# Long attention: three rotating banks for the pieces of the maxima, and the maxima turned by one 64-row product

### Which function is being tuned?

```
q_r = jnp.einsum('bshq,hqr->bhsr', q_big, W_qr)
k_r = jnp.einsum('bld,hdr->bhlr', kv_rope, W_kr)
scores = jnp.einsum('bhsr,bhlr->bhsl', q_r, k_r)
attn = jax.nn.softmax(scores, axis=-1)
ctx_c = jnp.einsum('bhsl,bld->bhsd', attn, kv_rope)
```

### What does the change do?

The pieces rotate over three banks (5, 6, 7) and no longer over two (6, 7). Bank 5 had been kept for the row sums and the turned maxima; the row sums now use bank 6 and the turned maxima bank 7, each between two pieces of the cycle, with waits for this. The places of the seven pieces in a round go from (0, 0, 6, 8, 10, 14, 16) to (0, 4, 8, 8, 9, 14, 16), where place p is ahead of part p of the 16. The negated maxima lie as 64 rows by 14 columns (in a tile 64 x 128 in float32r, the other columns zero) and not 128 x 7, and are turned by one product with a 64 x 64 identity in float32r; VectorE makes them with two reductions of 64 partitions each. The copy and the DMAs to the shift rows follow the new layout. The first batch goes the same way.

```diff
-        WEIGHED, SUMMED = 4, 5
+        WEIGHED, MAXIMA, LAST_SUMMED, SUMMED, TURNED = 4, 5, 5, 6, 7
-        PLACES = (0, 0, 6, 8, 10, 14, 16)
+        PLACES = (0, 4, 8, 8, 9, 14, 16)
+        SHARED = 2 * NT + 2
...
-                    for e, at, tiles, a, z in ((0, 0, (0, 3), 0, 128), (0, 384, (3, 4), 0, 64),
-                                               (1, 0, (3, 4), 64, 128), (1, 64, (4, NT), 0, 128)):
...
+                    for e, odd, t, side in ((0, 0, 0, 0), (0, 1, 0, 1), (1, 0, 3, 1), (1, 1, 4, 0)):
+                        n, row = 4 - odd, side * NT + t
+                        sp.dma_start(sh[64 * e:64 * e + 1, s, :].rearrange("o (g j) -> o g j", j=64)[:, odd::2, :].bitcast(FP32),
+                                     nmh[row:row + n, s, :].bitcast(FP32)).then_inc(m_in[s], 16)
...
-                    if not (known(b, 1) and n < 2):
-                        pe.wait_ge(mx_done, PIECES * b + n - 1)
-                    maxima(6 + (PIECES * s + n) % 2, s, n, half).then_inc(mx_ready, 1)
+                    pe.wait_ge(mx_done, PIECES * b + n - 2)
+                    if n == SHARED and not known(b, 2):
+                        pe.wait_ge(sm_done, b - 1)
+                    if n == TURNED - MAXIMA:
+                        pe.wait_ge(high_done, b)
+                    maxima(MAXIMA + n % 3, s, n, half).then_inc(mx_ready, 1)
...
                 def turn(s, b):
-                    pe.wait_ge(nm_ready, b + 1)
-                    if not known(b, 2):
-                        pe.wait_ge(sm_done, b - 1)
-                    pe.matmul(PS[SUMMED][0:NT, 0:128], nm[:, s % 2, :], G["ident"][:, :],
+                    pe.wait_ge(nm_ready, 2 * b + 2)
+                    pe.matmul(PS[TURNED][:, 0:64], nm[:, s % 2, :], eye[:, :],
                               start=True, stop=True).then_inc(nt_ready, 1)
...
                 def batch(s, b, left):
                     for i in range(UNITS // 4):
                         half = 0
+                        if i == 2 and left:
+                            turn((s + 1) % 4, b + 1)
...
                         if i == 0 and not known(b, 1):
                             pe.wait_ge(gathered, GATHERS * b)
-                            pe.wait_ge(high_done, b + 1)
+                            if left:
+                                pe.wait_ge(mx_done, PIECES * b + PIECES + SHARED - 2)
                             sums_by_quarters(acc[:, (s + 1) % 2])
-                        if i == 1 and left:
-                            turn((s + 1) % 4, b + 1)
...
-                    dve.tensor_reduce(nm[:, s % 2, :], top[:, s % 2], AX.X, ALU.max, negate=True).then_inc(nm_ready, 1)
+                    if not known(b, 2):
+                        dve.wait_ge(nt_ready, b - 1)
+                    for side in range(2):
+                        dve.tensor_reduce(nm[:, s % 2, NT * side:NT * side + NT], top[64 * side:64 * side + 64, s % 2],
+                                          AX.X, ALU.max, negate=True).then_inc(nm_ready, 1)
...
-                    act.activation(nmh[:, s % 2, :], PS[SUMMED][0:NT, 0:128],
+                    act.activation(nmh[:, s % 2, :], PS[TURNED][0:2 * NT, 0:64],
                                    ACT.Copy).then_inc(high_done, 1)
...
+                pool.memset(nm[:, :, :].bitcast(FP32), 0.0).then_inc(ones, 1)
+                pool.tensor_copy(eye[:, :], G["ident"][0:64, 0:64]).then_inc(ones, 1)
...
-            G["top"], G["nm"] = keep.sb("top", [128, 2, NT, NS]), keep.sb("nm", [128, 2, NT])
-            G["nmh"] = keep.sb("nmh", [NT, 2, 128], F32R)
+            G["top"], G["nm"] = keep.sb("top", [128, 2, NT, NS]), keep.sb("nm", [64, 2, 128], F32R)
+            G["nmh"], G["eye"] = keep.sb("nmh", [2 * NT, 2, 64], F32R), keep.sb("eye", [64, 64], F32R)
```

More of the change, by code:

```diff
@@ L1024, in attend_long @@
     with Stage(nc, f"att{l}") as st:
-        kh, q, top, nm, nmh = (G[n] for n in ("kh", "qt", "top", "nm", "nmh"))
+        kh, q, top, nm, nmh, eye = (G[n] for n in ("kh", "qt", "top", "nm", "nmh", "eye"))
         kl = st.sb("kl", [128, 2, L], F32R)
@@ L1105, in shifts @@
                     sp.wait_ge(high_done, b + 1)
-                    for e, at, tiles, a, z in ((0, 0, (0, 3), 0, 128), (0, 384, (3, 4), 0, 64),
-                                               (1, 0, (3, 4), 64, 128), (1, 64, (4, NT), 0, 128)):
-                        n = (tiles[1] - tiles[0]) * (z - a)
-                        sp.dma_start(sh[64 * e:64 * e + 1, s, at:at + n].rearrange("o (t p) -> o t p", p=z - a).bitcast(FP32),
-                                     nmh[tiles[0]:tiles[1], s, a:z].bitcast(FP32)).then_inc(m_in[s], 16)
+                    for e, odd, t, side in ((0, 0, 0, 0), (0, 1, 0, 1), (1, 0, 3, 1), (1, 1, 4, 0)):
+                        n, row = 4 - odd, side * NT + t
+                        sp.dma_start(sh[64 * e:64 * e + 1, s, :].rearrange("o (g j) -> o g j", j=64)[:, odd::2, :].bitcast(FP32),
+                                     nmh[row:row + n, s, :].bitcast(FP32)).then_inc(m_in[s], 16)
                 def sums(b):
@@ L1136, in _ @@
                 load_values(0)
-                sp.wait_ge(ones, 1)
+                sp.wait_ge(ones, 3)
                 shifts(0)
@@ L1221, in sums @@
                         for e in range(2):
-                            last = pe.matmul(PS[SUMMED][64 * e:64 * e + 64, 0:HALF], one[:, :], total[:, e, :],
+                            last = pe.matmul(PS[LAST_SUMMED][64 * e:64 * e + 64, 0:HALF], one[:, :], total[:, e, :],
                                              start=n == 0, stop=n == len(totals) - 1)
@@ L1238, in batch @@
                             pe.wait_ge(gathered, GATHERS * b)
-                            pe.wait_ge(high_done, b + 1)
+                            if left:
+                                pe.wait_ge(mx_done, PIECES * b + PIECES + SHARED - 2)
                             sums_by_quarters(acc[:, (s + 1) % 2])
-                        if i == 1 and left:
-                            turn((s + 1) % 4, b + 1)
+                pe.wait_ge(ones, 2)
                 pe.wait_ge(qk_in[0], 64 + (l - 1) * B // 4 * 64)
@@ L1258, in _ @@
                         maxima(half, 1, n, half)
-                pe.wait_ge(ones, 3)
+                pe.wait_ge(ones, 5)
                 emit(pe, batch)
@@ L1270, in tops @@
                     dve.wait_ge(mx_ready, PIECES * b + n + 1)
-                    dve.tensor_reduce(top[:, s % 2, n // NS, n % NS:n % NS + 1], PS[6 + (PIECES * s + n) % 2][:, 0:SB],
+                    dve.tensor_reduce(top[:, s % 2, n // NS, n % NS:n % NS + 1], PS[MAXIMA + n % 3][:, 0:SB],
                                       AX.X, ALU.max).then_inc(mx_done, 1)
@@ L1313, in _ @@
                     scored = PS.all[:, a:a + NS * 512].rearrange("p (c k) -> p c k", c=NS)[:, :, 0:SB]
-                    dve.tensor_reduce(nm[:, 0, t:t + 1], scored, AX.XY, ALU.max, negate=True).then_inc(mx_done, NS)
+                    dve.tensor_reduce(top[:, 0, t, 0:1], scored, AX.XY, ALU.max).then_inc(mx_done, NS)
                 dve.wait_ge(mx_done, PIECES)
-                dve.engine_nop().then_inc(nm_ready, 1)
+                dve.wait_ge(ones, 2)
+                for side in range(2):
+                    dve.tensor_reduce(nm[:, 0, NT * side:NT * side + NT], top[64 * side:64 * side + 64, 0, :, 0:1],
+                                      AX.X, ALU.max, negate=True).then_inc(nm_ready, 1)
                 for n in range(NT):
@@ L1321, in _ @@
                 dve.wait_ge(placed, B - 2)
-                dve.reciprocal(rsb[:, 1, :], PS[SUMMED][:, 0:HALF]).then_inc(last_inverted, 1)
+                dve.reciprocal(rsb[:, 1, :], PS[LAST_SUMMED][:, 0:HALF]).then_inc(last_inverted, 1)
                 dve.wait_ge(last_inverted, 1)
@@ L1363, in batch @@
                     for i in range(UNITS // 4):
+                        if i == 2 and left:
+                            high((s + 1) % 4, b + 1)
                         for u in range(4 * i, 4 * i + 4):
@@ L1367, in batch @@
                             row_sums(b - 1)
-                        if i == 1 and left:
-                            high((s + 1) % 4, b + 1)
                     if left:
@@ L1402, in place @@
                     pool.tensor_tensor(ctxT[:, :, b * S:b * S + S], c, r, ALU.mult).then_inc(placed, 1)
-                pool.wait_ge(ones, 3)
+                pool.wait_ge(ones, 5)
                 for b in range(B):
```

### What does the profiler show before the change?

The page is one execution under the profiler, slowest core; times in us unless marked ns, Lnnn a source line. Parts: engine busy times, 40 slices in busy tenths (PEclk is TensorE's granted clock), DMA queues, the critical chain, the costliest instruction groups (busy, mean ns, idle before and its releaser), DMA issues. The chain is left out here.

```text
span 2347.2 us, 38608 instructions
## 1 busy us (share of the span) xinstructions
PE 2203.3 (94%) x13814; PEld 1538.0 (66%) x13814; DVE 1476.7 (63%) x2468; ACT 950.1 (40%) x1433; POOL 1093.4 (47%) x612
## 2 busy tenths in 40 slices
PE   6768999999999998999999999898999999998998
PEld 4447998665555557666555555897655555577997
DVE  2775444577777757787777775412777777744444
ACT  2442443434455442113544454112354455424443
POOL 0330332047777760563777777101177777722332
PEclk9878999999999999999999999898999999998999
DMA  4472732474555513226455451384845446303332
GB/s 83 131 249 84 224 116 81 114 174 99 136 116 116 121 30 126 60 81 149 99 124 128 103 135 30 123 336 181 237 94 129 110 108 136 74 5 111 116 116 82
DMA packets 124358, 285.60 MB, mean 122 GB/s; under 512 B 33371, under 2 KB 76207, under 8 KB 120476
## 3 DMA queue, kind: packets, MB, share of 16 engines
q1 hardware_dynamic: 123548, 281.96, 44.8%
q0 software_dynamic: 672, 1.84, 0.2%
HBM read 237.15 MB, written 46.41 MB: 121 GB/s over the span
## 5 line engine op out<-in xcount | busy, mean ns | idle before, releaser
L1271 DVE TENSOR_REDUCE keep_top<-banks 128x1 f32<-128x500 f32 x945 | 604.2, 675 | 241.9 <-PE banks L1181 236.3
L1341 ACT ACTIVATE att_ex<-banks 125x896 f32<-125x896 f32 x576 | 524.3, 919 | 236.3 <-PE banks L1174 216.8
L1206 PE MATMUL banks<-att_ex,att_v 125*64 125x448 f32 x2304 | 464.7, 545 | 0.0
L1394 POOL TENSOR_TENSOR att_acc<-att_acc,att_ex 125x896 f32<-125x896 f32 x186 | 391.8, 2106 | 74.0 <-ACT att_ex L1341 60.8
L1394 POOL TENSOR_TENSOR att_acc<-att_acc,att_two 125x896 f32<-125x896 f32 x141 | 297.2, 2108 | 161.4 <-DVE att_two L1283 161.4
L1181 PE MATMUL banks<-keep_kh,keep_qt 64*128 64x500 f32 x1230 | 369.8, 420 | 2.6 <-PEq L598 1.2
L1206 PEld LDWEIGHTS banks<-att_ex,att_v 125*64 125x64 f32 x2304 | 152.5, 136 | 247.1 <-issue 188.4
L1174 PE MATMUL banks<-att_sh,att_on 64*125 64x448 f32 x1152 | 296.7, 365 | 0.0
L1174 PE MATMUL banks<-att_ql,keep_kh 64*125 64x448 f32 x1152 | 296.1, 363 | 0.0
L1709 PE MATMUL banks<-moe_xs,moe_w 128*128 128x448 f32 x1272 | 285.6, 374 | 5.4 <-DVE moe_w L1805 3.8
L1283 DVE TENSOR_TENSOR att_two<-att_ex 125x896 f32<-125x896 f32 x144 | 243.1, 1688 | 59.6 <-ACT att_ex L1341 57.2
(11 more groups left out here) (271 smaller groups left out, 2725.5 us busy)
## 6 DMA issues: line engine op xcount, KB each, us to landing
keep_kh<-kvt_hi SPq DMA_DIRECT2D x96, 375.0 KB, 5.2
att_kl<-kvt_lo SPq DMA_DIRECT2D x96, 375.0 KB, 7.3
q_rows<-mats_q SPq DMA_DIRECT2D x24, 896.0 KB, 4.9
keep_qt<-q_rows SPq DMA_DIRECT2D x96, 224.0 KB, 5.9
moe_raw<-L_experts_dram SPq DMA_DIRECT2D x53, 384.0 KB, 4.2
att_v<-kvn SPq DMA_DIRECT2D x24, 720.0 KB
sort_wu<-L_experts_dram SPq DMA_DIRECT2D x14, 1024.0 KB, 8.3
moe_cb<-comb_rows SPq DMA_DIRECT2D x62, 224.0 KB
```

The lines of the kernel that those rows point to most:

```text
L1206: last = pe.matmul(PS[WEIGHED][64 * e:64 * e + 64, 0:HALF], v[:, s // 2, u, s % 2, :], ex[:, u % RING, e, :], start=u == 0, stop=u == UNIT ...
L1271: dve.tensor_reduce(top[:, s % 2, n // NS, n % NS:n % NS + 1], PS[6 + (PIECES * s + n) % 2][:, 0:SB], AX.X, ALU.max).then_inc(mx_done, 1)
L1341: act.activation(ex[:, u % RING], scored, ACT.Exp).then_inc(exp_done, 1)
L1394: pool.tensor_tensor(a, a if n else ex[:, 0], two[:, i] if k == 2 else ex[:, k], ALU.add).then_inc(gathered, 1)
```

### How fast was the old version?

| what | before |
|---|---|
| time, median of 3 runs | 2348.38 us (2343.8 to 2348.43) |
| the profiled execution: its own time, its span | 2348.98 us, 2347.2 us |
| TensorE busy | 2203.3 us (94%) |
| VectorE busy | 1476.7 us (63%) |
| ScalarE busy | 950.1 us (40%) |
| GpSimd busy | 1093.4 us (47%) |
| granted TensorE clock, mean | 0.961 of full speed |
| tops (VectorE reductions of a piece) | 945 of 675 ns |
| exponentials of a unit (ScalarE) | 576 of 919 ns |
| pieces of the maxima (TensorE) | 1230 of 420 ns |
| turns of the maxima (TensorE) | 96 of 274 ns (two records for each turn) |

### Did it help?

The kernel needs nearly the same time, 0.48% less.

| | before | after |
|---|---|---|
| time, median of 16 runs each | 2344.47 us (2339.73 to 2352.8) | 2332.61 us (2328.06 to 2342.51) |
| ratio | 1 | 0.9952, 95% interval 0.994 to 0.9964 |
| profiled execution: time, span | 2348.98 us, 2347.2 us | 2332.07 us, 2330.3 us |

The ratio is 11.3 us of 2344.47. First the page of the kernel after, part 1 and three rows of part 5: busy time, mean duration in ns, idle time before and what ended it. The line of the scores is now 1175 (1174 before), that of the pieces 1182 (1181 before).

What follows compares the result with a forecast made beforehand. In the long attentions TensorE was taken to have work almost without a break. From 2348.4 us, less 9.6 (turn), less 1 (third bank), plus 1 (second reduction): about 2339 us, 8 times in 10 within 2327 to 2350.

Steps and rivals of the forecast that it cites:

- the main term: Turn of the maxima on TensorE: holds the next product up about 0.1 us, not 0.31; 48 batches, 9.6 us saved.
- The price of the places: New places of the pieces in a round: expected to leave ScalarE's hold unchanged, with no gain in the sum.
- the reason given for the turn's cost: Old turn on TensorE: two passes with 128 columns; new one: one pass with 64 columns, about 0.1 us.
- the third bank's price: Third bank for the pieces, against TensorE's waits for VectorE's tops (7.9 us): -1 us in the sum, 2 at most.
- the hold: In each round the third unit's scores wait for ScalarE's first exponential, 0.37 us, 53.4 us in all; no change expected.
- the slower way: Single piece at place 0: row halves out of step, first exponential 0.1 us later in 144 rounds, +14 us; slower 0.10.
- The second reduction of the maxima on VectorE: 0.2 us once a batch, hidden in the loop; on the path ahead of the first batch, three times, +1 us.

### Why was the prediction right?

The prediction was 2339 us from 2348.4, 9.4 us faster. The change gained 11.3 us (ratio 0.9952, interval 0.994 to 0.9964, which is 8.4 to 14.1 us). The time itself came out lower, 2332.61 us, also because the kernel before had a median of 2344.47 us over 16 runs, 3.9 us below that of the first three. The sign, the size and the main term were right. The price of the places and the reason given for the turn's cost were off, and the third bank's price stays uncertain.

**The cause.** The kernel became faster because the product that turns the maxima no longer holds TensorE up for 0.31 us at the start of every third round. Now one half of the rows goes on after 0.01 us and the other after 0.13 us. With that product and its layout put back alone, the ratio to the kernel before was 0.9985 (0.9971 to 0.9999) instead of 0.9952, and the loop of the second long attention, from the first to the last product that weighs the values, took 379.1 us, against 376.1 changed and 379.8 before: 3.0 of the 3.7 us.

**The turn at 0.2 us a batch, 9.6 us in all: right.** It was expected to hold the next product up for 0.1 us where it had been 0.31. From the turn to the next exponential it takes 1.52 us now; with the old turn it took 1.73, of which 0.31 were the turn's, so 0.10 are left. That is 0.21 us in each of 48 batches, 10 us. The loops of the three layers, which hold 45 of the 48 turns, show 9 us, and with the old turn put back the timed median rose by 7.7 us (2340.32 against 2332.61).

**The reason given for it: half right.** The prediction took the old turn for two passes of 128 columns, as the trace has two records for it. When the old turn's operands were made float32r and nothing else, the next product started 0.15 us after the turn and not 0.31. At the clock of that stretch (granted 1.00, the 2.4 GHz level) one pass of 128 columns fewer would be 53 ns; the 0.16 us that vanished are as long as three (3 x 128 / 2.4 = 160 ns). The second record of the old turn starts 0.11 us after the first, as long as two passes. The Trainium skill, "FP8 and Floating Point Precision", under "TensorE Precision Notes", has true float32 as four passes through the array, and these 0.16 us agree. Passes alone don't give the price of every shape: for a turn of 64 rows and 64 columns float32 cost 0.11 us more than float32r in its own half of the rows (0.244 against 0.133 us, medians over the turns of a loop), where three passes would be 0.08 us. The change of type alone brought 2.4 of the turn's 3.0 us a layer; fewer rows and columns brought the other 0.6. With 64 rows and 64 columns but in float32 the loop took 377.7 us: the shape alone brings 1.4 of the 3.0 us, so the two parts overlap. There the other half of the rows could start at once, but a unit's exponential waits for both halves. In "TensorE: Matmul & The Clock Gate", "The mechanism", the Trainium skill says that products in different row groups overlap; the trace agrees, with scores that start 0.01 us after such a turn.

**The new places of the pieces change nothing: right that the hold would not shrink, a little too low in the sum.** ScalarE's hold before the third unit grew, from 53.4 us in all to 62.6, and was 61.6 us with the old places put back alone, so it is not the places that lengthened it. The second exponential does start sooner, a pair takes 1.73 us and not 1.97, but that gains nothing further on: the first weighing follows the first exponential by 3.24 to 3.25 us with either set of places, in each of the three kinds of round. With the old places put back alone the ratio was 0.9942 (0.9924 to 0.996), and the loop 0.7 us longer. So the places are worth some 2 us where the prediction had none. It is spread over the rounds at about 0.015 us each (0.7 us over 48), and about 0.01 us of that is an earlier start of the first exponential, which has one piece ahead of it in place of two: the opposite of what the prediction feared for the slower way.

**The third bank for the pieces, 1 us and at most 2: too low in the profiles, not resolved by the timed runs.** In the loop it is worth nothing, if the parts add up: the new turn and the third bank together took 3.0 us off it, and the new turn alone took 3.0 us. At the opening of a layer, where the pieces of the second batch come one after another, TensorE did wait for VectorE. For the second long attention the pieces with their fillers took 5.6 us (1074.41 to 1080.05) on two banks and 3.9 us (1069.42 to 1073.35) on three, and TensorE's waits for the tops fell from 7.9 us, 19 times, to this:

```profile
  DVE keep_top L1275: 1.4, 5
```

With the old places on three banks they were 3.5 us, 12 times. From the first turn of that layer to its first weighing, before and after (length, busy time of each engine, granted clock, DMA share, GB/s):

```profile
1074.10:1084.60 10.50, 10.06 (x62) 6.77 (x62) 8.37 (x13) 4.17 (x6) 1.32 (x1) 0.84 0.57 132
```

```profile
1069.30:1078.20 8.90, 8.88 (x61) 7.46 (x61) 7.72 (x13) 4.17 (x6) 1.32 (x1) 0.81 0.46 109
```

That is 1.6 us less in this layer alone, and every other kernel with three banks has 8.4 to 9.0 us there. In the first long attention almost nothing came of it (9.97 us before, 9.7 to 10.0 with three banks), and in the third the clock stands between (13.1 us before at a granted clock of 0.61, 8.7 to 12.1 with three banks). The timed runs leave 0.9 us for the bank: 11.3 us, less 11.5 for the loops, plus 1.05 for the second reduction. But their interval is nearly 3 us to either side.

**The second reduction of the maxima on VectorE, +1 us: right.** It was put at 0.2 us, three times, rounded up. From the first piece of a layer to the first turn it took 12.40 us before and 12.75 after, in each of the three layers: +1.05 us. The pair of reductions takes 0.34 us there.

**The slower way, +14 us by halves out of step: did not come.** With a single piece ahead of the first unit, the first exponential was to start 0.1 us later in each round. It doesn't. In the kernel with the old turn and the new places, 1.73 us passed from turn to exponential, where the kernel before had 1.74, and in the rounds without a turn it also started 0.01 us sooner.

### What carries over to other kernels?

A small float32 product between two streams of half-height float32r products costs far more than its size says: here 0.31 us for a 128 x 7 matrix, on the critical engine, and half of that went when only its type was changed. Ask first whether such a helper product (a turn, a row sum) can take the cheaper type, then whether it fits in one half of the array. When a place in a schedule is to be moved, ask what reaches the end of the round: here the second exponential came 0.2 us sooner, and the time from the first exponential to the weighing stayed at 3.24 to 3.25 us. And when the effect is under half a per cent, compare the length of the same loop in both traces, and in each layer: it gave 0.7 or 0.8 us in all three, where the timed runs had an interval eight us wide.

### What did the hardware show that was not expected?

- The float32 turn of 128 columns, two records in the trace, cost 0.16 us more than the one record of float32r: as long as three more passes of 128 columns at 2.4 GHz, not one.
- The float32 turn in one half of the rows let the other half start in the first 0.01 us and held its own half up for 0.25 us; in float32r it was 0.13 us. A turn over all 128 rows held both halves up, for 0.15 us in float32r and 0.31 us in float32.
- The same opening of a layer ran at a granted clock of 0.61 in one profile and 0.81 in another, and took 13.1 and 8.8 us. A stretch of 25 us inside a loop ran at a mean of 0.80 in one profile: the clock fell from 1.00 to 0.50 (the 1.2 GHz level) about 1 us after TensorE had stood idle for 2.2 us. What set either off isn't known.
